# Two quantized convolutions on eight cores: the second one's input written as int16 bits and read as f16

### Which function is being tuned?

```python
def _quant_ste(x, bits):
    n = float(2 ** (bits - 1) - 1)
    s = jnp.max(jnp.abs(x)) + 1e-12
    xq = jnp.round(x / s * n) / n * s
    return x + jax.lax.stop_gradient(xq - x)

def _L0_conv_ref(x, w1, gamma1, beta1, w2, gamma2, beta2):
    identity = x
    out = _qconv(x, w1)            # _quant_ste of both, 3x3, padding 1
    out = _bn(out, gamma1, beta1)
    out = jax.nn.relu(out)
    out = _qconv(out, w2)
    out = _bn(out, gamma2, beta2)
    out = out + identity
    return jax.nn.relu(out)
```

### Which lines change?

ScalarE reads the sums of an image from `ring` and writes scale, bias and relu of them as 16-bit integers straight into `q[:, r % 2]`, in two passes, one for the even and one for the odd rows. TensorE reads the same bits as f16, where a small integer k is k times 2^-24; `unit_steps` takes that factor out again. VectorE's pass with the large number goes, and so does the pairing of images. For images 0, 1 and 31 VectorE does the odd rows in two passes of its own. The two halves of a row now lie side by side in `q`, so the matmuls start at other columns (`Z_COL`), and GpSimd clears the left edge once behind the first convolution.

```diff
+Z_COL = (0, 29, 1, 30)
+SUBNORMAL = 2.0 ** -24
-SHARED_Z = 2
-PAIRED = 22
...
-GROUPS_C = groups_c()
+SHARED_Z = (0, 1, B - 1)
...
+        def sums_of(r, e):
+            return ring[:, SLOT_C[r], :].rearrange("p (e k i b) -> p e k i b", e=2, k=2, i=PAIRS)[:, e]
+        def z_rows(r):
+            return q[:, r % 2, 1:1 + H, :]
+        def z_whole(r, e):
+            return z_rows(r).bitcast(I16)[:, :, 1:1 + W].rearrange("p (i e) (k b) -> p e k i b", e=2, k=2)[:, e]
...
             for r in range(SLOTS + 1, B):
                 j = SLOT_C[r]
-                sp.wait_ge(z_ready, AFTER_C[r] + 1)
+                sp.wait_ge(z_read, AFTER_C[r] + 1)
+                if AFTER_C[r] in SHARED_Z:
+                    sp.wait_ge(z_odd_read, SHARED_Z.index(AFTER_C[r]) + 1)
...
+            pool.wait_ge(own_done, B * CH)
+            nc.gpsimd.memset(q[:, :, :, 0:1], 0.0).then_inc(edge_cleared, 1)
...
-                pe.wait_ge(z_ready, r + 1)
+                pe.wait_ge(z_read, r + 1)
+                if r in SHARED_Z:
+                    pe.wait_ge(z_odd_read, SHARED_Z.index(r) + 1)
...
-                                           q[:, r % 2, first:first + H - BV + 1:BV, AT_COL[dx]:AT_COL[dx] + W2],
+                                           q[:, r % 2, first:first + H - BV + 1:BV, Z_COL[dx]:Z_COL[dx] + W2],
...
-            for group in GROUPS_C:
-                for r in group:
-                    if r >= SLOTS:
-                        act.wait_ge(x_loaded[SLOT_C[r]], 16 * LOADS_C[r])
-                lo, hi = min(SLOT_C[r] for r in group), max(SLOT_C[r] for r in group)
-                here = ring[:, lo:hi + 1:max(hi - lo, 1), :]
-                if group[0] < SHARED_Z:
-                    here = here[:, :, 0:HW // 2]
-                nc.scalar.activation(here, here, ACT.Relu, bias=v("z_bias"), scale=v("z_scale")).then_inc(z_scaled, 1)
+            for r in range(B):
+                if r >= SLOTS:
+                    act.wait_ge(x_loaded[SLOT_C[r]], 16 * LOADS_C[r])
+                if r >= 2:
+                    act.wait_ge(y2_done, r - 1)
+                for e in range(1 if r in SHARED_Z else 2):
+                    op = nc.scalar.activation(z_whole(r, e), sums_of(r, e), ACT.Relu,
+                                              bias=v("z_bias"), scale=v("z_scale"))
+                op.then_inc(z_read, 1)
...
-                return (lambda: nc.vector.tensor_scalar(v("unit"), x_rng, 1.0 / LEVELS, None, ALU.mult),
+                held_as = (1.0, SUBNORMAL)[n]
+                return (lambda: nc.vector.tensor_scalar(v("unit"), x_rng, 1.0 / (LEVELS * held_as), None, ALU.mult),
...
-            def scale_odd_rows(r):
-                odd_rows = ring[:, SLOT_C[r], HW // 2:HW]
-                link(nc.vector.tensor_scalar(odd_rows, odd_rows, v("z_scale"), v("z_bias"), ALU.mult, ALU.add))
-                link(nc.vector.tensor_scalar(odd_rows, odd_rows, 0.0, None, ALU.max))
+            def z_odd(r):
+                if r >= SLOTS:
+                    dve.wait_ge(x_loaded[SLOT_C[r]], 16 * LOADS_C[r])
+                if r >= 2:
+                    dve.wait_ge(y2_done, r - 1)
+                link(nc.vector.tensor_scalar(sums_of(r, 1), sums_of(r, 1), v("z_scale"), v("z_bias"), ALU.mult, ALU.add))
+                nc.vector.tensor_scalar(z_whole(r, 1), sums_of(r, 1), 0.0, None, ALU.max).then_inc(z_odd_read, 1)
 
             dve.wait_ge(rate_ready, 2)
             for r in range(B):
-                if r < SHARED_Z:
-                    scale_odd_rows(r)
-                dve.wait_ge(z_scaled, [r in group for group in GROUPS_C].index(True) + 1)
-                if r >= 2:
-                    dve.wait_ge(y2_done, r - 1)
-
-                sums = ring[:, SLOT_C[r], :].rearrange("p (e k i b) -> p k e i b", e=2, k=2, i=PAIRS)
-                for k in range(2):
-                    here = q[:, r % 2, 1:1 + H, HELD * (1 - k):HELD * (1 - k) + W2].rearrange("p (i e) b -> p e i b", e=2)
-                    op = nc.vector.tensor_scalar(here, sums[:, k], MAGIC, MAGIC, ALU.add, ALU.subtract)
-                op.then_inc(z_ready, 1)
+                if r in SHARED_Z:
+                    z_odd(r)
                 if r > 1:
                     count2(r - 2)
                     if r - 2 < B - Y2_BANKS:
                         take_out(r - 2)
```

More of the change, by code:

```diff
@@ L12 @@
 F16 = mybir.dt.float16
+I16 = mybir.dt.int16
 CORES = 8
@@ L218, in build_program @@
         cleared = sem("cleared")
+        edge_cleared = sem("edge_cleared")
         range_found = sem("range_found")
@@ L240, in build_program @@
         aggregated = sem("aggregated")
-        z_scaled = sem("z_scaled")
-        z_ready = sem("z_ready")
+        z_read = sem("z_read")
+        z_odd_read = sem("z_odd_read")
         y2_done = sem("y2_done")
@@ L326, in _ @@
                 j = SLOT_C[r]
-                sp.wait_ge(z_ready, AFTER_C[r] + 1)
+                sp.wait_ge(z_read, AFTER_C[r] + 1)
+                if AFTER_C[r] in SHARED_Z:
+                    sp.wait_ge(z_odd_read, SHARED_Z.index(AFTER_C[r]) + 1)
                 sp.dma_start(ring[:, j, :], y1_d[:, place_at(r), :]).then_inc(x_loaded[j], 16)
             for k in range(YPARTS):
-                sp.wait_ge(z_ready, X_AFTER[k] + 1)
+                sp.wait_ge(z_read, X_AFTER[k] + 1)
                 lo = XE * N2 if k == 0 else 0
@@ L468, in _ @@
             fold(3)
+            pe.wait_ge(edge_cleared, 1)
             for r in range(B):
@@ L788, in take_out @@
                 if r % YB == 0:
-                    dve.wait_ge(z_ready, r + 3)
+                    dve.wait_ge(z_read, r + 3)
                 nc.vector.tensor_copy(y2_at(r), psum[:, r % Y2_BANKS, 0:N2]).then_inc(y2_out, 1)
```

### What did one profiled run look like?

The page is one execution under the profiler, slowest core; times in us unless marked ns, Lnnn a source line. Parts: engine busy times, 40 slices in busy tenths (PEclk is TensorE's granted clock), DMA queues, the critical chain, the costliest instruction groups (busy, mean ns, idle before and its releaser), DMA issues.

```text
span 611.1 us, 11191 instructions; the slowest of 8 cores (607.3 to 611.1 us)
## 1 busy us (share of the span) xinstructions
PE 396.0 (65%) x4478; PEld 313.4 (51%) x4478; DVE 534.9 (88%) x879; ACT 394.5 (65%) x299; POOL 273.9 (45%) x303
## 2 busy tenths in 40 slices
PE   0000000000499999999999999999999288888620
PEld 0000000000078888888888888888888145545410
DVE  1199997777888999999999999999999899999676
ACT  0000000000099999999999999999994399998536
POOL 2000000000068989989898998989987000000000
PEclk9999999999999999999999999999999689999965
DMA  8999999999506999999999980000000489999989
GB/s 231 331 340 343 333 342 339 344 339 333 180 40 196 290 337 316 338 327 341 321 325 314 334 318 6 2 2 1 3 2 1 154 285 319 341 342 333 338 307 336
DMA packets 18196, 153.18 MB, mean 251 GB/s; under 512 B 2144, under 2 KB 3296, under 8 KB 7136
## 3 DMA queue, kind: packets, MB, share of 16 engines
q1 hardware_dynamic: 17280, 151.08, 73.5%
q10 hardware_dynamic: 864, 1.39, 0.9%
HBM read 117.14 MB, written 35.32 MB: 249 GB/s over the span
## 4 chain that ended last, share of the span: by engine, by line
PE 52%; DMA 21%; DVE 18%; ACT 4%; issue 2%; SPq 1%; ACTq 0%; POOLq 0%; POOL 0%; DVEq 0%
PE psum L456 20%; PE psum L409 16%; DMA ring<-x 12%; DVE ring L627 6%; DMA ring<-y_spill 5%; DVE q L812 4%; DMA ring<-gamma_rows 4%; PE psum L406 4%; PE psum L407 4%; PE psum L438 4%; ACT ring L564 2%; ACT ring L556 2%; PE psum L477 2%; SPq L304 1%; PE psum L444 1%
## 5 line engine op out<-in xcount | busy, mean ns | idle before, releaser
L509 ACT ACTIVATE ring<-ring,numbers 128x1680 f32<-128x1680 f32 (+1 forms) x64 | 107.8, 1687 | 120.4 <-DVE numbers L671 120.4
L368 POOL TENSOR_TENSOR ring<-ring 128x392 f32<-128x392 f32 x128 | 134.1, 1047 | 35.1 <-ACT ring L534 35.1
L456 PE MATMUL psum<-q,w_t 128*128 128x196 f16 x1432 | 147.3, 250 | 0.0
L350 POOL TENSOR_TENSOR ring<-q 128x420 f16<-128x420 f16 (+1 forms) x65 | 59.7, 919 | 166.7 <-DVE q L700 165.7
L713 DVE CUSTOM_DVE_ANT_0 ring<-psum,ring 128x784 f32<-128x784 f32 x128 | 122.7, 958 | 11.2 <-POOL ring L370 8.2
L720 DVE BATCH_NORM_STATS2 ring<-ring 128x6 f32<-128x392 f32 x256 | 131.3, 553 | 0.0
L456 PEld LDWEIGHTS psum<-q,w_t 128*128 128x128 f16 x1432 | 126.4, 96 | 0.3
L627 DVE TENSOR_REDUCE ring<-ring 128x1 f32<-128x3136 f32 x29 | 97.8, 3416 | 14.7 <-DMA ring<-x 14.7
L519 ACT ACTIVATE q<-ring,numbers 128x1456 f16<-128x1456 f32 (+1 forms) x61 | 107.2, 1757 | 0.0
L534 ACT COPY ring<-psum 128x588 f32<-128x588 f32 (+1 forms) x128 | 91.0, 711 | 20.4 <-PE psum L438 9.8
L556 ACT ACTIVATE ring<-ring,numbers 128x6272 f32<-128x6272 f32 (+2 forms) x22 | 87.8, 4065 | 10.8 <-DMA ring<-y_spill 6.7
(11 more groups left out here) (98 smaller groups left out, 433.1 us busy)
## 6 DMA issues: line engine op xcount, KB each, us to landing
ring<-x SPq DMA_DIRECT2D x47, 1568.0 KB, 33.5
y_spill<-ring SPq DMA_DIRECT2D x18, 1568.0 KB, 12.1
ring<-y_spill SPq DMA_DIRECT2D x18, 1568.0 KB, 21.2
out<-ring SPq DMA_DIRECT2D x14, 392.0 KB, 4.1
ring<-x SPq DMA_DIRECT2D x12, 392.0 KB, 24.7
ring<-x_own SPq DMA_DIRECT2D x3, 1568.0 KB, 37.3
ring<-w ACTq DMA_DIRECT2D x2, 576.0 KB, 22.6
ring<-x_own SPq DMA_DIRECT2D x1, 980.0 KB, 32.9
```

The source lines that it names most:

```text
L368: op = nc.gpsimd.tensor_tensor(here[:, 0:2], here[:, 2:4], here[:, 4:5].broadcast_to([P, 2, CN2]), ALU.add)
L456: mm = pe.matmul(bank, w1_t[:, ODD_ROW * row + 5 * k + weight, :], rows(c, row + 2 * k)[:, :, AT_COL[at_col]:AT_COL[at_col] + W2], start=( ...
L509: nc.scalar.activation(here, here, ACT.Identity, bias=v("magic"), scale=v("x_steps")).then_inc(scaled, 1)
```

### How fast was the old version?

| | before |
|---|---|
| time, median of 3 runs | 613.94 us (613.6 to 658.58) |
| profiled execution: its own time | 612.99 us |
| profiled execution: span of the slowest core | 611.1 us |
| DVE (VectorE) busy | 534.9 us, 88% of the span |
| PE (TensorE matmul) busy | 396.0 us, 65% |
| ACT (ScalarE) busy | 394.5 us, 65% |
| POOL (GpSimd) busy | 273.9 us, 45% |

### What happened to the run time?

The kernel now needs 1.3% more time.

| | before | after |
|---|---|---|
| time, median | 613.83 us (613.6 to 658.58, 4 runs) | 621.71 us (620.97 to 622.25, 4 runs) |
| ratio to before, 95% interval | | 1.0134 [1.0122, 1.0146] |
| profiled execution: own time, span | 612.99, 611.1 us | 621.4, 619.5 us |
| DVE busy | 534.9 us (88%) | 481.7 us (78%) |
| ACT busy | 394.5 us (65%) | 408.9 us (66%) |

What follows compares the result with a forecast made beforehand. The prediction took ScalarE, at 3.4 to 3.5 us per image in the second convolution, as the limit. 7 to 12 us lost less 1 to 3 us returned gave about +6 us: 619.5 us, range 610 to 630 us.

Steps and rivals of the forecast that it cites:

- ScalarE's passes become the limit; image 31 is ready at 588 to 593 us: Second convolution: 61 ScalarE passes take 103 to 108 us from 484.7 us; image 31 was ready at 581.1 us before.
- the price taken for a pass: ScalarE, second convolution: 1.69 to 1.77 us for each pass of 1568 elements, 61 passes.
- The loads of the ring start about 2 us earlier, and this lead is lost in ScalarE's queue: Second convolution: ring loads, held up at 488 us, start about 2 us earlier, but ScalarE at 3.4 to 3.5 us/image loses this.
- TensorE's last image gives back up to 1.9 us, as the clock holds: End of second convolution: TensorE's last image took 3.91 us at a fallen clock; a held clock returns up to 1.9 us.
- The output stage gains about 1 us, because the loads of x are done: Final output stage: about 1 us gained, because the loads of x will be done by then.
- The middle of the forecast's terms: Whole kernel: 7 to 12 us lost less 1 to 3 us returned, stated as about +6 us.
- Slower by over 2% if the int16 passes with rows of 28 cost 1.87 us: Second convolution, rival: 61 passes take 114 us, image 31 ready at 599 us, kernel about 630 us; chance 0.2.
- About 611 us if passes overlap to 1.5 us, as the transfers then set the end: Second convolution, rival: back-to-back ScalarE passes overlap to 1.5 us, the DMA queue sets the end, about 611 us; no separate chance.

### Why was the prediction right?

The forecast was 619.5 us, some 6 us slower than before; measured were 621.71 us, 8 us slower. The main cause of the outcome is ScalarE. The change took the two converting passes off VectorE, which had been only one of two full engines, and gave ScalarE 61 short passes, 1.67 us from start to start, without a gap but one. From ScalarE's first pass of the second convolution to the last image, image 31, being ready for TensorE it took 104.9 us instead of 96.4 us, and those 8.5 us are the loss. With 14 of the passes handed to VectorE the kernel took 614.12 us instead of 621.71 us, about as long as before the change (613.66 us).

- *ScalarE's passes become the limit; image 31 is ready at 588 to 593 us.* Right: 590.4 us. Of the price taken for a pass, the 1.69 us was measured on passes from f32 to f32 in this same stage, and the 1.77 us was interpolated between rounding passes of the first convolution, which read and write in other patterns; that the latter came so near to the 1.78 us of a pass here was luck in part. The sum also left out two things of opposite sign. 61 passes of 1.78 us are 108.6 us; the overlap of 0.11 us between passes takes off 6.5 us, and a wait of 2.7 us for TensorE at the start, while the first image was multiplied at a granted clock of 0.56, adds to it: about 104.9 us.
- *The loads of the ring start about 2 us earlier, and this lead is lost in ScalarE's queue.* Right, though smaller. The first load that waits for a free slot left at 487.7 us instead of 488.7 us, and from 590 to 600 us the queue stood nearly empty (DMA share 0.04 and 0.00).
- *TensorE's last image gives back up to 1.9 us, as the clock holds.* Right in kind: the clock stayed at 1.00 with 7.0 us of matmuls in 10, and from image 31 being ready to its last matmul it took 3.0 us instead of 4.1 us. It gave back only 1.1 us. The forecast took 2 us for an image at full clock, where both traces show 2.35 us for its 48 matmuls at a granted clock of 1.00; and when image 31 was ready, TensorE still had, by estimate from its 96 last matmuls in 4.49 us, 0.7 us of image 30 to do. On six of the eight cores the last image had taken no more than 2.35 us before the change either; the clock had fallen on the other two (3.44 and 3.89 us), and one of these was the slowest.
- *The output stage gains about 1 us, because the loads of x are done.* Wrong. From the last matmul to the end it took 619.5 - 593.4 = 26.1 us after and 611.1 - 585.2 = 25.9 us before, and ScalarE's 14 passes of the output took 13.23 us in both. Before the change, too, the loads were nearly out of the queue when the first output left at 590.9 us (DMA share 0.31 from 590 to 592 us), so there was little to gain. The middle of the forecast's terms is 9.5 - 1.9 - 1 = 6.6 us, and the traces show 9.3 - 1.1 + 0.2 = 8.4 us: this term is 1.2 us of the difference, and TensorE's last image 0.8 us.
- *Slower by over 2% if the int16 passes with rows of 28 cost 1.87 us.* It did not come so: a pass took 1.78 us, and the next one started 1.67 us after it. The int16 in it costs nothing: with f16 written instead, a pass took 1.77 us, the matmuls 347 ns either way, and the kernel 621.54 us.
- *About 611 us if passes overlap to 1.5 us, as the transfers then set the end.* The passes did not overlap so far. The time for a faster ScalarE was about right: with one pass per image, 2.90 us instead of 3.35 us, the kernel took 612.63 us. The reason was not: neither there nor with 14 passes given to VectorE did ScalarE wait for a transfer in this stage; it waited for TensorE to free one of the two buffers.

What the prediction did not split is why an image costs ScalarE 3.35 us. With whole rows written in two passes it cost 3.18 us (kernel 617.69 us), with whole rows in one pass 2.90 us. So about 0.28 us of each image is the fixed part of a second pass, and 0.17 us goes with the even and odd rows in runs of 28. Of a slot, a pass reads the same 1568 consecutive numbers in both kernels with two passes, so the 0.17 us most likely lie in the writing; this is argued from the code and not tested. Whether they come from the short runs or from writing every other row was not tried.

### What carries over to other kernels?

Taking a pass off the busiest engine is worth only the distance to the next one, and less if the pass's work is merged into that next one in smaller pieces: count its instructions and their fixed part, not only its elements. When an engine starts to write straight into a buffer that another one reads, the copy between them was also a decoupling; with two buffers, look for the wait that appears as soon as the writer gets faster.

### What did the runs show of the hardware?

- ScalarE writes int16 as fast as f16 (1.78 and 1.77 us for 128x1568 from f32), and TensorE's matmuls on f16 numbers of the size k x 2^-24 take the same 347 ns as on those of the size k.
- Passes of 1568 elements that write even or odd rows in runs of 28 started 1.67 us apart on ScalarE, passes that write whole rows of 56 started 1.59 us apart. In whole rows, two passes of 1568 elements cost 0.28 us more than one of 3136 (3.18 and 2.90 us).
- TensorE kept its higher clock (1.00, so 2.4 GHz) from 500 to 590 us, while ScalarE let it work 6.9 to 7.0 us of every 10.
